# One megabyte of the adjacency load of a graph attention layer, cut into 26 transfers of eight partitions

## The diff under test

The second half of chunk `m = 2` of row block 1 (counted from 0; steps 16 to 23, rows 4 to 7 of each partition), one transfer of 128 partitions x 4 rows x 2048 columns, is loaded by 26 transfers of eight partitions each. Thirteen are large: eight partitions, four rows, 2048 columns, 64 KB written. Thirteen are small: they cover the last 24 partitions one row at a time, eight partitions x one row x 2048 columns, 16 KB written, and the last of those is cut in two of 1024 columns. They are issued large, small, large, small, and have a semaphore of their own. The bytes, their places and all other transfers stay.

```diff
+        SMALL = (1, 2 * D * 2, 1)
+        EIGHT = 8
+
         def landing(s, d0, half):
+            if (s, d0, half) == SMALL:
+                return small_loaded, 16 * len(small_parts())
+            return landing_of(s, d0, half)
+
+        def small_parts():
+            wide = [(p0, 0, HALF, 0, 2 * COLS) for p0 in range(0, P, EIGHT)]
+            narrow = [(p0, e, e + 1, 0, 2 * COLS) for p0, *_ in wide[13:] for e in range(HALF)]
+            p0, e, e1, _, _ = narrow.pop()
+            narrow += [(p0, e, e1, 0, COLS), (p0, e, e1, COLS, 2 * COLS)]
+            return [part for two in zip(wide[:13], narrow) for part in two]
...
             m = d0 // (2 * D)
-            return adj_loaded[m][half], (s + (m > 0)) * 16
+            skipped = (d0, half) == SMALL[1:] and s >= SMALL[0]
+            return adj_loaded[m][half], (s + (m > 0) - skipped) * 16
...
                 for half in range(2):
+                    if (s, d0, half) == SMALL:
+                        for p0, e0, e1, c0, c1 in small_parts():
+                            nc.gpsimd.dma_start(marks4[p0:p0 + EIGHT, m, HALF * half + e0:HALF * half + e1, c0:c1],
+                                                adj_halves[s, half, p0:p0 + EIGHT, e0:e1, 2 * P * d0 + c0:2 * P * d0 + c1]) \
+                                .then_inc(small_loaded, 16)
+                        continue
```

More of the change, by code:

```diff
@@ L124, in gat_layer @@
         alone_loaded = [[sem(f"alone_loaded{c}{half}") for half in range(2)] for c in range(2 + CH + CH // 2 + CH)]
+        small_loaded = sem("small_loaded")
         seen_made = sem("seen_made")
@@ L224, in pieces, with landing_of @@
             return [(2 * D * m, 2 * D) for m in range(CH // 2)]
+        SMALL = (1, 2 * D * 2, 1)
+        EIGHT = 8
         def landing(s, d0, half):
+            if (s, d0, half) == SMALL:
[7 more added lines that the diff above has]
+            return [part for two in zip(wide[:13], narrow) for part in two]
+        def landing_of(s, d0, half):
             if s == S - 1:
```

## The computation

```python
def reference(x, adj, W, a):          # x 8192x64 f32, adj 8192x8192 int32 of 0 and 1
    h = x @ W
    f1, f2 = h @ a[:64, 0], h @ a[64:, 0]
    e = leaky_relu(f1[:, None] + f2[None, :], 0.01)
    e = where(adj > 0, e, -1e12)
    h_prime = softmax(e, axis=1) @ h
    return layernorm(x + elu(h_prime), axis=-1)
```

## The kernel as it stood

| | before |
|---|---|
| time, median of 3 | 675.01 us (674.97 to 675.07) |
| profiled execution: its time | 674.71 us |
| profiled execution: its span | 672.9 us |
| PE busy | 617.2 us, 92% |
| ACT busy | 571.3 us, 85% |
| DVE busy | 545.4 us, 81% |
| POOL busy | 255.8 us, 38% |
| granted TensorE clock, mean | 0.984 |
| DMA written, all queues | 72.87 MB, mean 108 GB/s |
| HBM read | 270.57 MB, 405 GB/s over the span |

### Profiler output for the unedited kernel

One profiled execution on the slowest core, in us unless ns is written; L12 is line 12 of the kernel. 1 busy time (PEld: TensorE's weight loads), 2 busy tenths in 40 slices (PEclk: granted clock), 3 DMA queues, 4 the chain that ended last, 5 costly groups with the idle time before them and its releaser, 6 DMA issues.

```text
span 672.9 us, 23328 instructions
## 1 busy us (share of the span) xinstructions
PE 617.2 (92%) x10472; PEld 611.7 (91%) x10472; DVE 545.4 (81%) x954; ACT 571.3 (85%) x597; POOL 255.8 (38%) x340
## 2 busy tenths in 40 slices
PE   5789998999989999999999998999999999999990
PEld 5689898999989999999999998999999999999990
DVE  4698776889868897787978887788887889798986
ACT  3699885999859996899959997699978999699950
POOL 4299951620252219812216112353135245421030
PEclk9999999999999999999999998999999999999995
DMA  9999999999999999999999999999999999999960
GB/s 173 108 108 109 108 108 109 110 108 109 109 109 108 109 110 108 109 109 109 110 109 108 109 109 108 108 108 110 108 107 107 108 108 107 108 107 104 103 138 19
DMA packets 52087, 72.87 MB, mean 108 GB/s; under 512 B 1808, under 2 KB 28432, under 8 KB 51984
## 3 DMA queue, kind: packets, MB, share of 16 engines
q0 software_dynamic: 47520, 67.11, 101.7%
q1 hardware_dynamic: 3120, 3.15, 1.4%
q10 hardware_dynamic: 1344, 1.08, 0.5%
HBM read 270.57 MB, written 2.10 MB: 405 GB/s over the span
## 4 chain that ended last, share of the span: by engine, by line
PE 71%; POOL 9%; DMA 8%; ACT 4%; DVE 3%; another core or an unknown queue 2%; issue 2%; ACTq 0%; DVEq 0%
PE acc L927 54%; PE turned L911 14%; DMA marks<-in_adj_dram 7%; ACT signs L544 4%; POOL parts L270 2%; POOL parts L266 2%; POOL sums L265 2%; PE acc L864 2%; PE acc L892 1%; PE acc L885 1%; POOL tree L426 1%; DMA w_in<-in_L_gnn_W_dram 1%; POOL tree L435 1%; POOL marks L394 1%
## 5 line engine op out<-in xcount | busy, mean ns | idle before, releaser
L544 ACT ACTIVATE signs<-f1row,f2huge 128x1024 fp8e4<-128x1024 f32 x512 | 541.3, 1159 | 14.1 <-DVE edges L672 10.9
L927 PE MATMUL acc<-parts,edges 128*128 128x130 f16 x8192 | 508.9, 220 | 6.3 <-DVE edges L672 3.2
L927 PEld LDWEIGHTS acc<-parts,edges 128*128 128x128 fp8e5 x8192 | 476.4, 98 | 8.0 <-DVE f1row L613 4.6
L672 DVE TENSOR_TENSOR edges<-turned,signs 128x512 int32<-128x512 int32 x256 | 176.8, 691 | 95.4 <-PE turned L911 87.9
L911 PE MATMUL turned<-ident,marks 128*128 128x128 bf16 x2048 | 156.8, 220 | 24.5 <-DMA marks<-in_adj_dram 23.2
L678 DVE TENSOR_TENSOR edges<-turned,edges 128x512 int32<-128x512 int32 x256 | 174.5, 682 | 0.0
L699 DVE TENSOR_TENSOR seen<-turned,seen 128x512 int32<-128x512 int32 x256 | 174.4, 681 | 0.0
L394 POOL DMA_DIRECT2D marks<-in_adj_dram x90 | 68.8, 768 | 234.7 <-PE turned L911 228.2
L911 PEld LDWEIGHTS turned<-ident,marks 128*128 128x128 bf16 x2048 | 125.8, 98 | 27.6 <-issue 14.0
L509 ACT COPY raw<-acc 128x390 f32<-128x390 f32 (+1 forms) x48 | 18.4, 456 | 55.5 <-PE acc L927 54.6
L321 POOL TENSOR_TENSOR tiny<-tiny 128x8 f32<-128x8 f32 x21 | 4.2, 200 | 51.6 <-DVE tiny L316 50.5
(11 more groups left out here) (116 smaller groups left out, 198.7 us busy)
## 6 DMA issues: line engine op xcount, KB each, us to landing
marks<-in_adj_dram POOLq DMA_DIRECT2D x46, 1024.0 KB, 52.5
marks<-in_adj_dram POOLq DMA_DIRECT2D x28, 512.0 KB, 58.2
marks<-in_adj_dram POOLq DMA_DIRECT2D x16, 256.0 KB, 65.7
out_dram<-x_all SPq DMA_DIRECT2D x1, 1792.0 KB, 7.2
x_all<-in_x_dram SPq DMA_DIRECT2D x1, 1024.0 KB, 5.6
x_all<-in_x_dram ACTq DMA_DIRECT2D x1, 1024.0 KB, 7.4
out_dram<-dev SPq DMA_DIRECT2D x1, 256.0 KB, 2.6
w_in<-in_L_gnn_W_dram ACTq DMA_DIRECT2D x2, 16.0 KB, 4.7
```

Source lines behind the costliest of these rows:

```text
L544: nc.scalar.activation(signs8[:, d % 4, :, c], f1row[:, side], ACT.Relu, bias=f2huge[:, 2 * d + c:2 * d + c + 1], scale=HUGE, saturate=Fal ...
L672: nc.vector.tensor_tensor(pos32[:, d % 4], turned32[:, d % 2], signs32[:, d % 4], ALU.bitwise_and) \
L927: last = nc.tensor.matmul(at(kind, k), made[:, d % 4, P * k:P * k + P, c], parts[:, t, kind], start=(d == 0 and c == 0 and k == k0), stop= ...
```

## A guess before measuring

The prediction took the load of `adj` on never-idle DMA engines as the bound; 675.0 us plus 6.0 us for 40 KB more on each of eight engines gave 681.0 us, range 677.5 to 685.5.

## Timing with the edit

The kernel needs nearly the same time, 0.28% more.

The changed kernel took 677.4 us (median of 9 executions, 676.25 to 677.74) against 675.12 us (median of 9, 674.94 to 675.9): ratio 1.0028, 95% interval 1.002 to 1.0037. It is slower, by 2.3 us; the forecast was 681.0 us. The nine times lie in two groups, 676.25 to 676.87 us and 677.4 to 677.74 us; the profiled execution is the longest, 677.74 us.

A forecast was written before the change was run, and what follows sets the result against it.

The forecast's parts named there:

- The direction: Whole kernel: slower, with a chance of 0.85, against 0.13 within 0.2% and 0.02 faster.
- the mechanism: Load of the cut megabyte: eight-partition transfers load engines unevenly; the lag stays to the last landing, 6.0 us.
- The forecast's sum: Last landing: 40 KB more on each of eight engines, 6.0 us at 109 GB/s, added to 675.0 us.
- the size of the imbalance: Cut megabyte: 13 large transfers on one half of the engines, 104 KB an engine instead of 64 KB, 6.0 us.
- A second term: Last landing: the whole 6.0 us lag counted; no amount was set for engines being uneven before the change.
- the further issues: GpSimd at the cut megabyte: 25 more issues, about 19 us, costing nothing as later loads lie some 50 us deep.

## Afterwards

### Why the prediction was wrong

**The direction and the mechanism were right.** The forecast was that cutting the megabyte leaves some of the 16 DMA engines with more bytes than others, that this lag is never made up since every later transfer needs all engines and the queue is never empty, and that it shows at the end. The main cause of the measured loss of 2.3 us (677.4 against 675.12 us) is that lag: the last landing came at 650.4 instead of 648.5 us, 1.9 us later, and the first of the 16 engines kept its shift of 1.96 us unchanged from 164 us to the end. It is shown by two runs: with 16 equal transfers of eight partitions, which load the engines evenly, the kernel took 675.39 us against 675.13; with the same 26 sizes in the same order, but the small ones of a shape that puts all large ones on one half of the engines, it took 680.53 us. The forecast's sum adds up (40 KB more an engine at 109 GB/s over 16 engines are 6.0 us); what it was fed with was wrong.

**The step that failed is the size of the imbalance.** The forecast let every transfer of eight partitions take the next turn between two halves of the engines, so that all 13 large ones met on one half: 52 rows of 2048 columns an engine instead of 32, 6.0 us. In the trace of the changed kernel the heavier engines have 40 rows and the others 24, and the landings of the two are 4.9 us further apart than before, which is 16 rows of 0.305 us. Large transfers, of eight partitions and four rows, do take turns; small ones, of eight partitions and one row, all went to the same eight engines and took no turn. So the large ones split 7 to 6 and all the small ones joined the seven. 8 rows too many at 0.305 us are 2.4 us, and the further 4-byte packets add about 0.45 us, an estimate. Two runs bear this out. Eight large and 32 one-row transfers, which would load the engines evenly if all took turns and give 48 rows against 16 if the one-row ones take none, took 4.2 us more than the kernel before (679.33 against 675.13). With small ones of four rows of 512 columns the full alternation is back, and the kernel took 5.4 us more.

The Trainium skill, "DMA: Bandwidth & Descriptors", section "Why a DMA increments its semaphore by 16 and not by 1", says that transfers issued from GpSimd put their data on some number k of engines, and when k is under 16 on k engines in a row from a rotating cursor, with which the traces agree as far as the large ones went to eight engines in turns; the numbers of the engines aren't recorded. It also names an exception: some direct copies are given k = 16 with their partitions divided among the engines. One partition to each of the first eight engines would look like what the one-row transfers did, all on one set with no turn taken (48 against 16 rows, 4.2 us). Which copies are meant the section doesn't say, so why the shape decides stays open.

**A second term stood at nothing: the engines were uneven before.** The forecast added the whole lag to the time. In the kernel before, eight engines end their last load at 638.5 to 641.3 us and eight at 647.2 to 648.5 us. Only the latest counts. Six of the eight engines that got more were of the first, leading group, and their 2.9 us vanished in their lead. The other two were trailing ones, but not the last, with about 1.0 us in hand: they moved the last landing from 648.5 to 650.4 us, by 1.9 us. The extra rows, plus the small packets, minus that 1.0 us, give 1.9 us for the change (2.4 + 0.45 - 1.0), 5.6 us for the cut by columns (6.1 + 0.45 - 1.0) and 4.6 us for the 32 small ones (4.9 + 0.7 - 1.0, with 0.7 an estimate, 0.45 scaled by 39 to 25 transfers); the measured medians are 2.3, 5.4 and 4.2 us more than before. These sums were made after the runs; only the last landings (1.9, 5.6 and 5.5 us later) test them, and the 5.5 has one engine that ended 1.0 us after the next to last.

**TensorE added about 1 us in the longer executions of the change.** In its three profiled executions (677.6 to 677.9 us) the first turn of squares of the last piece begins at 651.6 to 651.8 us, over 1 us after the landing at 650.4 to 650.5, and TensorE waited for no landing after 490 us. It had waited 2.04 us for one until 489.1 us, 2.8 us later than it was through with that wait in the kernel before. Then, from 489.6 us on, the granted clock was at half for 3.4 us, which costs 1.7 us of work at full clock; in the kernel before, the wait there was 1.39 us and the clock stayed whole. Without these 1.7 us TensorE would have been at the last piece before 650.4 us and would have waited for it. The executions near 676.5 us, 1.8 us over the 674.7 us of the profiled execution before, would be those where the last landing alone counts. Of the 17 executions of the change eight are of this lower group, and none of them was profiled, so this remains an inference; the 2.3 us are a median that falls into the upper group, and a second series of seven had its median in the lower one, at 676.53 us.

The two groups may also have a second source. With twelve large transfers a long execution (677.36 us) did end with a wait for its last landing, at 651.1 us, 0.8 us after the next to last, and a packet of 0.945 us for instructions had begun at 649.0 us. Whether such a packet meets the last engine or not would make a difference of nearly the same size. That the large ones' turn starts at the other set in some executions of the change was not excluded either, though twelve large transfers, an even number, show two groups as well.

**What held.** The forecast let the further issues cost nothing, and so it was: GpSimd took 14.1 us for 26 (the forecast's estimate was 19 us for 25), while the engines had some 50 us of work queued, and with 16 transfers of eight partitions in place of the one the kernel was as fast as before.

### What to carry to other kernels

Where DMA engines are the limit and always busy, ask for every odd-shaped transfer how its bytes fall on the 16 engines. Here an unevenness of eight rows, once in the kernel, was paid at the end, less what the loaded engines happened to have in hand. Transfers of few partitions with equal sizes cost nothing here, while a change of shape at equal bytes (one row of 2048 columns or four of 512) moved the time by 3 us. Before pricing such a shift, look at when each engine raises the semaphore of the last transfer: the sum counts for the engine that ends last.

### What the runs showed of the hardware

- A transfer of eight partitions and four rows put its data on eight engines, and the next one of that shape on the other eight. Beside the data there was one further packet of 4 bytes for each packet of data: 520 for 520 in the change, 512 for 512 with 16 large transfers, 832 for 832 with small ones of 512 columns. They took 9 ns each (median), against 324 ns for a row of 2048. That they lie on the engines without data is an inference.
- A transfer of eight partitions and one row put its data on the same eight engines in all three kernels that have them, and did not move the turn of the larger ones.
- Half of the engines fall behind the other half by nearly 9 us over this kernel. The queue that loads instructions has 84 packets of 16 KB of 0.945 us each, and the trace shows such packets starting 0.30 us after a row, where that engine's next row then comes late. Spread over eight engines, those up to a given time make 2.1 us an engine at 169 us, 7.0 us at 486 us and 9.6 us at 648 us; the first and last of the 16 landings were then 2.8, 7.4 and 10.0 us apart. No run changed the instructions, so that these packets are the cause is not tested.
- After waits of TensorE of 2.0 us and more the granted clock was halved for 3.4 us: from 411.1 and 489.6 us on in all three profiled executions of the change, and from 409.4 us on, after 2.15 us, in the kernel before. After 1.39 us at 484.95 us in the kernel before it was not. The length of the wait alone doesn't decide it: after 1.86 us at 187.80 us in the kernel with 16 large transfers the clock fell (from 190.7 us on), and after 1.91 us at 187.52 us in the kernel before it did not.
